# Shift rows placed directly for all head pairs, exponentials six ticks behind the maxima, and the last pair worked by halves of the queries

**Profiler page.** One profiled execution on the slowest core, in us unless ns is written; L12 is line 12 of the kernel. 1 busy time (PEld: TensorE's weight loads), 2 busy tenths in 40 slices (PEclk: granted clock), 3 DMA queues, 4 the chain that ended last, 5 costly groups with the idle time before them and its releaser, 6 DMA issues.

```text
span 94.6 us, 3979 instructions; the slowest of 8 cores (90.6 to 94.6 us)
## 1 busy us (share of the span) xinstructions
PE 84.7 (89%) x1752; PEld 40.5 (43%) x1752; DVE 68.7 (73%) x162; ACT 51.9 (55%) x83; POOL 16.6 (18%) x38
## 2 busy tenths in 40 slices
PE   6993998999999949999998999999999799999920
PEld 2243532235345416235354353443434356855910
DVE  0486799998778987348879999799932904885660
ACT  1556752220527954517769586796779980058700
POOL 7800005401003510002701050010410050000000
PEclk9999999999999995569999999999999999999997
DMA  2981442417854830020012030010001000000003
GB/s 28 185 230 16 111 97 79 109 42 172 199 110 77 241 77 7 1 84 7 7 25 71 2 90 0 12 31 1 8 13 22 0 7 0 0 0 0 7 3 111
DMA packets 6593, 5.40 MB, mean 57 GB/s; under 512 B 2683, under 2 KB 6320, under 8 KB 6576
## 3 DMA queue, kind: packets, MB, share of 16 engines
q1 hardware_dynamic: 6240, 4.94, 21.6%
q10 hardware_dynamic: 336, 0.20, 0.8%
HBM read 3.52 MB, written 1.47 MB: 53 GB/s over the span
## 4 chain that ended last, share of the span: by engine, by line
PE 67%; DVE 15%; DMA 6%; issue 4%; ACT 3%; SPq 2%; DVEq 0%
PE ps_out L690 16%; PE ps_max L598 13%; DVE maxes L1047 10%; PE ps_exp L650 6%; DMA fc_sb<-fconst 6%; PE ps_exp L665 6%; PE ps_max L613 3%; PE ps_exp L537 2%; PE ps_max L690 2%; PE ps_exp L542 2%; PE ps_max L831 2%; PE ps_max L729 2%; PE ps_out L788 2%; PE ps_exp L548 2%; PE ps_max L699 2%
## 5 line engine op out<-in xcount | busy, mean ns | idle before, releaser
L1047 DVE TENSOR_REDUCE maxes<-ps_max 128x1 f32<-128x512 f32 x64 | 41.7, 684 | 7.8 <-PE ps_max L613 6.5
L871 ACT ACTIVATE probs<-ps_exp 128x1024 f32<-128x1024 f32 x32 | 32.4, 1025 | 13.3 <-PE ps_exp L665 12.9
L598 PE MATMUL ps_max<-stack 59*32 59x512 bf16 x256 | 25.4, 402 | 1.5 <-DVE maxes L1047 0.8
L650 PE MATMUL ps_exp<-stack 59*32 59x512 bf16 x256 | 21.2, 401 | 0.5 <-ACT probs L871 0.5
L665 PE MATMUL ps_exp<-band_tab,bc_bits 64*32 64x128 bf16 (+4 forms) x512 | 21.2, 247 | 0.0
L613 PE MATMUL ps_max<-band_tab,bc_bits 64*32 64x128 bf16 (+4 forms) x256 | 17.6, 247 | 1.3 <-issue 1.3
L690 PE MATMUL ps_out<-probs,v_sb 128*32 128x256 f32 (+1 forms) x200 | 18.0, 433 | 0.0
L598 PEld LDWEIGHTS ps_max<-stack 59*32 59x32 bf16 x256 | 6.8, 92 | 16.7 <-issue 7.3
L665 PEld LDWEIGHTS ps_exp<-band_tab,bc_bits 64*32 64x32 bf16 x512 | 11.2, 95 | 2.8 <-issue 0.4
L650 PEld LDWEIGHTS ps_exp<-stack 59*32 59x32 bf16 x256 | 6.6, 94 | 5.4 <-issue 2.7
L613 PEld LDWEIGHTS ps_max<-band_tab,bc_bits 64*32 64x32 bf16 x256 | 7.5, 93 | 1.6 <-issue 1.6
(11 more groups left out here) (132 smaller groups left out, 104.8 us busy)
## 6 DMA issues: line engine op xcount, KB each, us to landing
stack<-image SPq DMA_DIRECT2D x12, 96.0 KB, 2.6
image<-parts SPq DMA_DIRECT2D x2, 192.0 KB, 3.3
band_tab<-band_line_dram SPq DMA_DIRECT2D x4, 90.0 KB, 3.8
bc_bits<-bconst SPq DMA_DIRECT2D x1, 304.0 KB, 5.8
w_sb<-weights SPq DMA_DIRECT2D x2, 128.0 KB, 4.1
image<-parts SPq DMA_DIRECT2D x4, 64.0 KB, 2.0
image<-parts SPq DMA_DIRECT2D x2, 128.0 KB, 3.1
y<-y_sb SPq DMA_DIRECT2D x2, 128.0 KB, 2.0
```

The costliest lines, as they stand in the source:

```text
L598: pe.matmul(turn_bank("max", n)[c * CHUNK:(c + 1) * CHUNK, :], q_stack[side, p, first:first + CHUNK], k_stack[side, p, :], start=True, sto ...
L650: pe.matmul(ps_exp[e % 2][c * CHUNK:(c + 1) * CHUNK, a, :], k_stack[side, p, first:first + CHUNK], q_stack[side, p, :], start=True, stop=F ...
L871: nc.scalar.activation(probs[g % 2][:, p % 2, :, kb, :], ps_exp[e % 2][:, :, :], ACT.Exp).then_inc(exped, 1)
L1047: nc.vector.tensor_reduce(maxes[p % 2][:, a, qb:qb + 1], turn_bank("max", n), mybir.AxisListType.X, ALU.max).then_inc(maxed, 1)
```

**Starting point.**

| | before |
|---|---|
| time, median of 3 runs | 97.32 us (95.11, 97.32, 97.44) |
| profiled execution, its own time | 96.36 us |
| its span on the slowest core (core 2), with that core's mean granted clock | 94.6 us, 0.957 |
| spans of the eight cores | 90.6 to 94.6 us |
| busy: PE, DVE, ACT, POOL | 84.7, 68.7, 51.9, 16.6 us |
| granted clock of TensorE on core 2, 36 to 42 us | 0.50 |
| granted clock, 16 to 34 us and 44 to 90 us | 1.00 |
| share of the DMA engines' time, 32 to 34 us | 0.95 |

**Task.**

```python
def attention(x, wq, bq, wk, bk, wv, bv, wo, bo, rel_bias):
    q, k, v = proj(wq, bq), proj(wk, bk), proj(wv, bv)      # (B, 16 heads, 512, 8)
    scores = jnp.einsum('bhqd,bhkd->bhqk', q, k) / np.sqrt(8)
    relative = ctx[None, :] - ctx[:, None]                  # key less query
    bias = rel_bias[relative_position_bucket(relative)]     # 32 buckets; keys at or after the query: bucket 0
    attn = softmax(scores + bias)
    out = jnp.einsum('bhqk,bhkd->bhqd', attn, v)
    return out @ wo.T + bo

def ffn(x, W_r, W_k, W_v, mu_r, mu_k):
    xr = mu_r * x + (1.0 - mu_r) * x_prev                   # x_prev: the token before
    xk = mu_k * x + (1.0 - mu_k) * x_prev
    return sigmoid(xr @ W_r.T) * (square(relu(xk @ W_k.T)) @ W_v.T)

x = x + attention(layernorm(x), ...)
return x + ffn(layernorm(x), ...)
```

**Modification.** The shift rows of all eight pairs are placed by eight transposes and two copies, and the DMA is gone; the last pair's second copy is on VectorE, all others are on ScalarE. The units start at ticks 14, 16, 18 and on, without a gap. The four units of the last pair each take half of the queries and two blocks of keys instead of all queries and one block; the product with V of the last group, its normalisation and the projection follow half by half. The bias of the projection is computed in tick 12 and no warm-up matmuls are issued in that tick. The SyncE program loads later stacks as units finish, and the weights of the feed-forward part and of the projection after the first sixteen units.

```diff
@@ -119,15 +119,12 @@
 TILES = 2 * NB
 MAX_TICKS = PAIRS * TILES
-SHIFT_LAG, LOADED_LAG, EXP_LAG = 4, 4, 9
-DIRECT_PAIRS = (0, 1, PAIRS - 1)
-FIRST_LOADED = 2
-FIRST_EXPS = (15, 17, 19, 21)
+SHIFT_LAG, EXP_LAG = 4, 6
 MAX_BANKS = 3
 EXP_UNITS = PAIRS * NB
-SELECT_TICK, V_TICK, PROJ_BIAS_TICK = 2, 6, 14
+SELECT_TICK, V_TICK, PROJ_BIAS_TICK = 2, 6, 12
 SELECT_TICKS = range(SELECT_TICK, SELECT_TICK + PARTS)
 V_TICKS = range(V_TICK, V_TICK + NB)
...
@@ -357,16 +352,14 @@
         def shift_pair_at(t):
             for p in range(PAIRS):
-                if t == TILES * (p + 1) - 1 + (SHIFT_LAG if p in DIRECT_PAIRS else LOADED_LAG):
+                if t == TILES * (p + 1) - 1 + SHIFT_LAG:
                     return p
             return None
         def exp_unit_at(t):
-            if t in FIRST_EXPS:
-                return FIRST_EXPS.index(t)
             e, odd = divmod(t - TILES - EXP_LAG, 2)
-            return e if not odd and len(FIRST_EXPS) <= e < EXP_UNITS else None
+            return e if not odd and 0 <= e < EXP_UNITS else None
         def pv_unit_at(t):
@@ -377,6 +370,16 @@
                 if not odd and e - 2 * NB * g in units:
                     return g, units.index(e - 2 * NB * g)
             return None
+        def halved(e):
+            return e // NB == PAIRS - 1
+        def halved_unit(e):
+            half, n = divmod(e % NB, HALF_NB)
+            return half, half_blocks(n)
         def normed_group_at(t, lag):
...
@@ -505,19 +501,20 @@
                     write_image(part, t, NEXT_CHANNELS, P, image_written)
             for part in range(1, PARTS):
                 load_band(part, FIRST_PAIRS, PAIRS, late_band_loaded)
-            sp.dma_start(wo_packed[:, :, :], wo_rows).then_inc(wo_loaded, 16)
-            sp.dma_start(w_sb[:, FR:FV + 1, :], weights[:, FR:FV + 1, :]).then_inc(ffn_loaded, 16)
             for t in range(2):
                 sp.wait_ge(image_written[t], 16 * PARTS)
-            for p in range(FIRST_LOADED, PAIRS - 1):
-                if p + FIRST_PAIRS < PAIRS:
-                    load_stacks(p + FIRST_PAIRS)
-                load_shift(p)
-                if p == 5:
-                    sp.wait_ge(o_packed_zeroed, 1)
-                    pack_output(0)
-            pack_output(1)
+            for p in range(2 * FIRST_PAIRS, PAIRS):
+                if p > 2 * FIRST_PAIRS:
+                    sp.wait_ge(exped, NB * (p - 2 * FIRST_PAIRS))
+                load_stacks(p)
+            sp.wait_ge(exped, NB * FIRST_HEADS)
+            sp.dma_start(w_sb[:, FR:FV + 1, :], weights[:, FR:FV + 1, :]).then_inc(ffn_loaded, 16)
+            sp.dma_start(wo_packed[:, :, :], wo_rows).then_inc(wo_loaded, 16)
+            sp.wait_ge(o_packed_zeroed, 1)
+            for g in range(PACKED_GROUPS):
+                pack_output(g)
             for half in range(HALVES):
...
@@ -626,25 +622,35 @@
                         if qb == NB - 1:
                             mm.then_inc(rows_transposed, 1)
-            def transpose_shift(p):
-                pe.wait_ge(shift_split, p + 1)
-                wait_turn("shift", p)
-                pe.matmul(turn_bank("shift", p)[0:4 * NB, 0:P],
-                          shift_parts[p % 2][:, :, :, :].rearrange("p a c q -> p (a c q)"),
-                          bits(slice(0, P), BC_IDENT, P), start=True, stop=True).then_inc(shift_transposed, 1)
+            def band_columns(half, blk, c):
+                end = min(blk * P + BAND - (P - CHUNK) + c * CHUNK, (half + 1) * HALF)
+                return max(blk * P, half * HALF), end
+            def banded(half, blocks):
+                return [blk for blk in blocks for start, end in [band_columns(half, blk, 0)] if start < end]
             def exp_scores(e, a):
                 p, kb = e // NB, e % NB
-                if kb == 0 and p in DIRECT_PAIRS:
-                    pe.wait_ge(shift_placed, 2 * DIRECT_PAIRS.index(p) + a + 1)
-                elif kb == 0 and a == 0:
-                    pe.wait_ge(shift_loaded[p % 2], 32 * ((p - FIRST_LOADED) // 2 + 1))
+                if kb == 0:
+                    pe.wait_ge(shift_placed[a], p + 1)
                 if e >= 2 and a == 0:
                     pe.wait_ge(exped, e - 1)
                 side = slice(SIDE * a, SIDE * a + ROWS)
+                if halved(e):
+                    half, blocks = halved_unit(e)
+                    for at, blk in enumerate(blocks):
+                        for c in range(CHUNKS):
+                            first = blk * P + c * CHUNK
+                            mm = pe.matmul(ps_exp[e % 2][c * CHUNK:(c + 1) * CHUNK, a, at * HALF:(at + 1) * HALF],
+                                           k_stack[side, p, first:first + CHUNK],
+                                           q_stack[side, p, half * HALF:(half + 1) * HALF],
+                                           start=at == 0, stop=blk == blocks[-1] and not banded(half, blocks))
+                    return mm
                 for c in range(CHUNKS):
                     first = kb * P + c * CHUNK
                     pe.matmul(ps_exp[e % 2][c * CHUNK:(c + 1) * CHUNK, a, :], k_stack[side, p, first:first + CHUNK],
@@ -657,6 +663,22 @@
                 if e == FIRST_PAIRS * NB and a == 0 and slot == 0:
                     pe.wait_ge(late_band_loaded, 32 * (PARTS - 1))
                 side = slice(SIDE * a, SIDE * (a + 1))
+                mm = None
+                if halved(e):
+                    half, blocks = halved_unit(e)
+                    for at, blk in enumerate(blocks):
+                        for c in range(CHUNKS):
+                            start, end = band_columns(half, blk, c)
+                            if start < end:
+                                last = BAND - 1 - (P - CHUNK - c * CHUNK) - (start - blk * P)
+                                band = bass.AP(band_tab, SIDE * a * BAND_SLOTS * PAIRS * BAND
+                                               + (slot * PAIRS + p) * BAND + last,
+                                               [[BAND_SLOTS * PAIRS * BAND, SIDE], [-1, end - start]])
+                                mm = pe.matmul(ps_exp[e % 2][c * CHUNK:(c + 1) * CHUNK, a,
+                                                             at * HALF + start - half * HALF:at * HALF + end - half * HALF],
+                                               bits(side, BC_CHUNK, CHUNK), band, start=False,
+                                               stop=slot == BAND_SLOTS - 1 and blk == banded(half, blocks)[-1])
+                    return mm
                 for c in range(CHUNKS):
                     width = min(BAND - (P - CHUNK) + c * CHUNK, LEN - kb * P)
                     last = BAND - 1 - (P - CHUNK - c * CHUNK)
@@ -669,13 +691,13 @@
             def p_v(g, step):
                 if g == LAST:
-                    kb = step
-                    products = [(last_bank[half], half * HALF, (half + 1) * HALF) for half in range(HALVES)]
+                    half, blocks = halved_unit(step)
+                    products = [(last_bank[half], kb, half * HALF, (half + 1) * HALF) for kb in blocks]
+                    pe.wait_ge(exped, 2 * NB * g + NB + step + 1)
                 else:
                     kb, first, end = PV_STEPS[step]
-                    products = [(ps_out, first, end)]
-                pe.wait_ge(exped, 2 * NB * g + NB + kb + 1)
+                    products = [(ps_out, kb, first, end)]
+                    pe.wait_ge(exped, 2 * NB * g + NB + kb + 1)
                 if step == 0:
                     if g == 0:
                         pe.wait_ge(v_ready, 1)
@@ -685,13 +707,12 @@
                         pe.wait_ge(o_copied, LAST)
                     else:
                         pe.wait_ge(o_copied, g)
-                for n, (bank, first, end) in enumerate(products):
+                for bank, kb, first, end in products:
                     for j in range(GH):
                         mm = pe.matmul(bank[32 * j:32 * j + 32, first:end], v_sb[:, kb, GH * g + j, :],
                                        probs[g % 2][:, j // 2, j % 2, kb, first:end],
                                        start=kb == 0, stop=kb == NB - 1 and (g == LAST or end == LEN))
-                    if n == len(products) - 1 or kb == NB - 1:
-                        mm.then_inc(pv_done, 1)
+                mm.then_inc(pv_done, 1)
             def project_output(half, g):
@@ -755,10 +776,11 @@
                     max_band(t)
                 if starting is not None:
                     exp_band(starting, 0, 0)
-                    exp_scores(starting, 1)
+                    last_scores = exp_scores(starting, 1)
                 elif scored is not None:
                     exp_band(scored, 1, 1)
-                    exp_band(scored, 0, 1).then_inc(exp_scored, 1)
+                    last_band = exp_band(scored, 0, 1)
+                    (last_band if last_band is not None else last_scores).then_inc(exp_scored, 1)
                 if t == 0:
```

(87 more changed lines are left out.)

**Effect.** New time over old: 1.024, so slower.

The kernel after took 97.81 us (median of 4 runs, 97.41 to 98.23); the kernel before, with one more run beside it, 96.62 us (95.11 to 97.44). Ratios here compare fast runs alone: of the kernel before those at 95.11 and 95.92 us (mean 95.5), since its other two, 97.32 and 97.44 us, lie over 1.5% above the fastest. The ratio is 1.024, 95% interval 1.012 to 1.036: slower, by some 2.3 us, where 95.7 us and a small gain were forecast. Whether it is slower by over 2% these runs do not settle.

A forecast was written before the change was run, and what follows sets the result against it. TensorE and VectorE were taken to bind in turn, TensorE from about 36 us. Gains of 1.9 less costs of 1.3 us gave 0.6 us; about another 1 us for an avoided stall made 97.3 - 1.6 = 95.7 us, range 93.4 to 97.8.

The forecast's parts named there:

- ScalarE's slack: Copies of five pairs: 0.9 us more a pair ahead of an exponential, nearly all hidden, say 0.3 us in the tail.
- the strongest way to the slower side: Exponential behind two copies late for its bank; TensorE waits 0.9 us in each of five pairs: 100.2 us; slower given 0.10.
- TensorE binds from about 36 us: Body: row-maximum reductions set the pace at 32 to 34 us, TensorE from about 36 us.
- The eight transposes for one: Shift rows of five pairs: one transpose, 0.15 us in the chain, becomes eight, 0.32 us; cost 0.8 us.
- The tail: After the last maximum: one and a half units shorter would be 1.6 us; 1.2 us counted as gain.
- from the last product with V to the last sum of y: Kernel end: projecting a half at once puts its last product ahead of most of the second half's 0.89 us; gain 0.4 us.
- the work that left the tail: Three half-units of scores and bands move from the tail into ticks where the reductions bind.
- the ScalarE term: Two copies of 588 ns for one of 261 ns, mostly hidden by slack; cost 0.3 us in the tail.
- The 0.3 us of a warm-up round left out: Warm-up matmuls: one round fewer is worth perhaps 0.3 us.
- The clock: TensorE's 1.35 us stall after 32 to 34 us, then half clock some 5 us; avoided in part of runs, about 1 us gained.

**Why the prediction was wrong.**

**The main cause.** With the exponentials six ticks behind the maxima, the copies of the shift rows on ScalarE became a bottleneck of the stretch from the first to the last maximum. It grew from 50.48 to 54.40 us (median core), and with the copies cut from 587 to 188 ns each, all else left, it was 51.95 us and the kernel took 95.48 us instead of 97.81. That is 2.45 of 3.92 us; the rest is mostly work that came over from the tail, because from the first maximum to the last sum of y the change cost 2.48 us and the short copies gave back 2.73. The copies follow the transposes in the tick in which an exponential unit's scores become ready, and stand ahead of its exponential: 1.2 us of copies, then 1.94 us for two exponentials, for which the product with V and the next scores wait. ScalarE's part of the chain at 32 to 64 us of core 0 went from none to 38.6%. TensorE's own idle time in the stretch, on core 0, was 1.7 us before, 2.9 us after and 1.5 us with short copies; the other part of the difference shows as longer busy time, which is modelled. With copies of full length, putting them behind that exponential gave back 1.2 us of the stretch, and doing them one tick earlier 1.5 us (96.46 us in all). Some 0.5 us of the time lies outside the spans of the cores and has no known cause; it stays when the copies are short, and it comes by itself when the kernel before places all rows directly.

**The step that failed: that ScalarE's slack, busy 55% of the span, hides nearly all of the copies, for 0.3 us in the tail.** The prediction priced the copies rightly, 0.9 us more a pair, and then set them against an average. The work that it put at 0.3 us cost 2.45 us of the stretch, or 2.73 us up to the last sum of y. The average said how much work ScalarE could take, not whether it could take 1.2 us at that place and at that lag. It named the right mechanism, copies ahead of an exponential, but only as the strongest way to the slower side, at 0.9 us in each of five pairs, so 4.5 us; measured was about half of that. It had TensorE wait for the bank of the next scores; on core 0 after, TensorE waited for exponentials mostly ahead of the product with V (1.6 us in 4 waits of its weight loads, 0.6 us before), and once 0.7 us for the bank (0.5 us before).

**A short lag belongs to the cost.** The kernel before with the same direct placement of all rows, but its exponentials nine ticks behind, had a median stretch of 50.46 us, as without it, though 1.2 us of copies stood straight ahead of two exponentials there too and no single gap of ScalarE ahead of an exponential was over 0.8 us. At that lag the slack did hide the copies: idle time ahead of the exponentials fell from 9.6 to 4.6 us, and nothing else moved. (Its time was 97.0 us, 1.018 of before with 1.009 to 1.027: 0.45 us of that is outside the spans, the rest is on its slowest cores and is not explained.) The kernel after with one tick more of lag had 51.90 us and took 96.85 us, though its tail was 0.8 us longer. An odd lag, seven or nine, also puts the copies into a tick without an exponential, where six puts them into a tick with one. So the length of the lag and the tick in which the copies fall are not told apart by these two; at six ticks, with the copies moved into a free tick, 1.5 us came back. And nine ticks were tried only in the kernel before. So the diff joined two things that a sum prices apart: a longer block on ScalarE, and less room around it.

**That TensorE binds from about 36 us: right in the main.** On core 0, with full clock, TensorE's lines have 83% of the chain at 36 to 66 us and the reductions 15.5%, in two pieces of 2.3 us around 47 and 59 us:

```profile
by line: PE ps_out L690 34.8%; PE ps_max L598 21.1%; DVE maxes L1047 15.5%; PE ps_exp L665 11.4%; PE ps_exp L650 9.3%; PE ps_max L613 4.5%; issue 2.2%; PE ps_max L632 1.0%; PE ps_max L623 0.5%
```

The eight transposes for one, forecast at 0.8 us, are not settled: 42 further ones lengthened the stretch of the kernel after by 0.85 us, by which price the 35 added cost 0.7 us, but at nine ticks the same 35 cost the median core of the kernel before nothing. Of the 3.92 us some 0.8 us is left after copies and transposes; one exponential unit and twelve matmuls of the product with V more lie in the stretch after (25 exponentials for 24, 144 matmuls for 132), which fits, but was not isolated.

**The tail: right; the gain in all: not.** From the last maximum to the last exponential's end 1.14 us were gained (1.2 forecast), from the last product with V to the last sum of y 0.37 us (0.4 forecast). But the work that left the tail was to go where the reductions bind, and so to cost nothing. With the ScalarE term nearly taken out, by short copies, the forecast would be 0.9 us less than before; measured were 0.25 us less from the first maximum to the last sum of y. The 0.3 us of a warm-up round left out did not show, though two rounds went (20 of these matmuls for 28): the first 24 ticks took 0.8 us more, 20.81 for 19.98 us, and with short copies 20.01.

**The clock: half right.** Before, two cores of the profiled execution had a stretch at half clock at 35 to 42 us, for 6.8 us (read as some 5) and 3.4 us, which began in or right after a pause of TensorE of 1.35 and 1.08 us. After, the pause there was at most 0.65 us, no core had half clock before its last few microseconds, and the stretch was 54.3 to 55.1 us on all eight instead of 49.9 to 53.4. The span of the slowest core was 2.0 us above the median core's before (94.6 and 92.6), 1.0 us after (95.9 and 94.9). The 1 us forecast for this is about what came in this one pair of executions. But core 3 of the kernel before paused for the same 1.35 us and kept its clock. Here are its pause in the chain (start us, us) and the stretch of 34 to 36 us on core 2 and then core 3 (busy us of each engine, then the granted clock, 0.81 and 1.00, the DMA share and GB/s):

```profile
34.40 1.35 issue
```

```profile
34.00:36.00 2.00, 0.71 (x24) 0.42 (x28) 1.02 (x2) 0.46 (x1) 0.39 (x2) 0.81 0.06 14
34.00:36.00 2.00, 0.71 (x27) 0.40 (x35) 1.09 (x2) 0.53 (x1) 0.39 (x2) 1.00 0.05 11
```

The DMA round trip of the shift rows was not the reason: without it, the kernel before still had pauses of 1.47 and 1.00 us and half clock for 3.4 us on one core. That the loads moved out of the crowded stretch ended them was not tested. The median of before's four runs, 96.62 us, holds two at 97.3 and 97.4 us and hides part of the loss: against its other two, at 95.1 and 95.9 us, the kernel lost 2.3 us.

On the price of the copies the Trainium skill, page "ScalarE: Activation LUTs", section "Step-by-step: what each stage is for", has one element per cycle and lane, 0.833 ns each, for any function. The trace agrees: 480 columns fewer took 399 ns off a copy, 0.83 ns each, though only two of the partitions hold data. The Trainium skill, page "Perfetto Trace Analysis", section "Optimizing Scalar/DVE Operations", says that ScalarE or VectorE can cause bubbles on other engines without being saturated, and that smaller instructions may then let work finish sooner. The first half is this case: ScalarE was busy 59% of the span of the slowest core after, and had 38.6% of the chain of core 0 at 32 to 64 us. Shorter copies did let work finish sooner here, but no run breaks the same work into smaller instructions.

**What to carry to other kernels.**

Before a block of work goes on an engine "with slack", look at what stands behind it in program order and how many ticks later the result is wanted, not at the engine's busy share: the same 1.2 us in front of two exponentials cost the median core nothing at nine ticks in the kernel before, and 2.45 us at six in the kernel after. When a change both lengthens a block and shortens the lag that hid it, price the two together. When a change moves work from the tail into the body, judge it by a stretch that holds both. And read idle time on a core with full clock: ahead of its exponentials ScalarE idled 13.3 us on the slowest core before, of which 4.7 us in two pieces while that core had half clock, and 9.6 us on core 0, in pieces of at most 0.8 us.

**What the runs showed of the hardware.**

- A copy on ScalarE of two partitions by 512 columns took 587 ns, much like one of 128 partitions (603 ns in the same profile): columns set its time, not partitions. By 32 columns it took 188 ns.
- VectorE took 687 ns for the same 2x512 copy, 100 ns more than ScalarE.
- The 128-column transposes with two output rows cost 20 ns each at the margin (0.85 us for 42), about half of the 43 ns that one takes in the chain (0.26 us for six), and nothing that the median core showed in the kernel before.
- Two cores stood still on TensorE for the same 1.35 us at the same place; one then had half clock for 6.8 us, the other kept its full clock.
- The time of an execution is not its slowest core's span alone: the part outside was 1.7 to 1.9 us with the shift rows of five pairs brought by DMA, and 2.1 to 2.4 us in every kernel that places them directly. What it consists of no trace shows.
